# Gates of chunk 0 and norm of chunk 1 moved beside the first steps of a selective-scan kernel, with ranks projected first

**Profiler page.** The page is one execution under the profiler, slowest core; times in us unless marked ns, Lnnn a source line. Parts: engine busy times, 40 slices in busy tenths (PEclk is TensorE's granted clock), DMA queues, the critical chain, the costliest instruction groups (busy, mean ns, idle before and its releaser), DMA issues. The chain is left out here.

```text
span 1516.3 us, 14229 instructions; the slowest of 8 cores (1512.0 to 1516.3 us)
## 1 busy us (share of the span) xinstructions
PE 1224.4 (81%) x4082; PEld 369.3 (24%) x4082; DVE 1307.9 (86%) x1063; ACT 954.3 (63%) x1343; POOL 1249.2 (82%) x554
## 2 busy tenths in 40 slices
PE   3689998789888878888878888788878887755986
PEld 1122222222222222222222222222222222212342
DVE  2079999999999999999999999999999999713464
ACT  3557675668566857685678576867675654314574
POOL 3069899989999999999999999999999999712252
PEclk9769999998999999998999999999999999956997
DMA  6345556656665656655565566555646564210000
GB/s 166 79 113 136 139 125 113 148 135 139 123 149 133 142 117 148 142 132 125 139 149 125 134 143 152 123 134 134 159 115 140 129 154 110 48 34 25 1 1 21
DMA packets 93260, 177.17 MB, mean 117 GB/s; under 512 B 19737, under 2 KB 21117, under 8 KB 93054
## 3 DMA queue, kind: packets, MB, share of 16 engines
q1 hardware_dynamic: 93182, 176.26, 50.6%
HBM read 121.14 MB, written 4.65 MB: 83 GB/s over the span
## 5 line engine op out<-in xcount | busy, mean ns | idle before, releaser
L937 POOL TENSOR_TENSOR hs<-hs,c_all 128x1536 f32<-128x1536 f32 x256 | 879.1, 3440 | 55.5 <-DVE hs L861 43.5
L861 DVE TENSOR_TENSOR_SCAN hs<-decay,drive 128x1024 f32<-128x1024 f32 (+1 forms) x352 | 687.3, 1975 | 0.0
L686 ACT ACTIVATE decay<-dd,a_neg 128x504 f32<-128x504 f32 x608 | 396.0, 706 | 262.3 <-DVE hs L861 248.1
L854 DVE TENSOR_TENSOR drive<-dd,b_bank 128x1024 f32<-128x1024 f32 (+1 forms) x352 | 370.0, 1076 | 34.2 <-PE b_bank L500 17.1
L514 PE MATMUL y_a<-hs,fold 128*64 128x512 f32 x1024 | 300.3, 655 | 12.1 <-POOL hs L937 10.8
L485 PE MATMUL y_a<-zeros 128*128 128x512 bf16 x928 | 245.8, 403 | 0.0
L952 POOL TENSOR_TENSOR drive_c<-dd,b_all 128x512 f32<-128x512 f32 x160 | 203.2, 1270 | 4.6 <-issue 4.5
L861 DVE TENSOR_TENSOR_SCAN hs<-second,drive_c 128x512 f32<-128x512 f32 x160 | 194.4, 1215 | 1.6 <-POOL drive_c L952 0.8
L686 ACT ACTIVATE second<-dd,a_neg 128x504 f32<-128x504 f32 x160 | 107.9, 674 | 63.7 <-DVE hs L861 63.7
L557 PE MATMUL work<-pad,w_tap 97*128 97x512 f32 x270 | 136.4, 636 | 2.9 <-POOL pad L961 2.9
L514 PE MATMUL y_b<-hs,fold 128*64 128x512 f32 x512 | 137.6, 617 | 0.0
(11 more groups left out here) (195 smaller groups left out, 1092.1 us busy)
## 6 DMA issues: line engine op xcount, KB each, us to landing
c_all<-crow_scratch SPq DMA_DIRECT2D x512, 128.0 KB, 4.5
dd<-stage SPq DMA_DIRECT2D x192, 256.0 KB, 5.9
b_all<-crow_scratch SPq DMA_DIRECT2D x320, 128.0 KB, 4.5
ysq<-crow_scratch SPq DMA_DIRECT2D x42, 64.0 KB
crow_scratch<-proj SPq DMA_DIRECT2D x8, 256.0 KB, 2.1
image<-in_x SPq DMA_DIRECT2D x4, 384.0 KB, 7.4
act_scratch<-hs SPq DMA_DIRECT2D x1, 1536.0 KB, 8.1
hact<-act_scratch SPq DMA_DIRECT2D x8, 192.0 KB, 3.1
```

What stands on the lines that cost most here:

```text
L686: i = act.activation(dst[:, :, lo:hi], src[:, :, lo:hi], ACT.Exp, scale=a_neg[:, k, t, n:n + 1])
L854: dve.tensor_tensor(drive[:, tiles, :], dd[:, place_no(c, k) % PLACES, tiles, 1, :], b_bank[:, :].rearrange("p (o t) -> p o t", o=1).broad ...
L861: dve.tensor_tensor_scan(dst, dec, drv, 0.0, ALU.mult, ALU.add).then_inc(done, 1)
L937: pool.tensor_tensor(r, r, c_all[:, at(c, NS, s) % CRING, :].rearrange("p (o t) -> p o t", o=1).broadcast_to([128, TILES, T]), ALU.mult).t ...
```

**Timings so far.**

- time, median of 3 runs: 1518.36 us (1518.29 to 1519.02)
- profiled execution: 1518.07 us, span 1516.3 us
- VectorE busy: 1307.9 us (86%)
- GpSimd busy: 1249.2 us (82%)
- TensorE busy: 1224.4 us (81%)
- ScalarE busy: 954.3 us (63%)
- first drive product of the scan: 81.33 us from the span's start

**Reference program.**

```python
def _ss2d(xh, ...):                       # xh is the layer-normed input
    xz = xh @ in_proj_w
    xc, z = jnp.split(xz, 2, axis=-1)     # z: the gate
    xc = conv_general_dilated(xc, conv_w, (1, 1), ((1, 1), (1, 1)), feature_group_count=DN)
    xc = silu(xc + conv_b)
    xs = ...                              # four directions of xc
    x_dbl = einsum('bkdl,kcd->bkcl', xs, x_proj_w)
    dts, Bs, Cs = x_dbl[:, :, :DT_R], x_dbl[:, :, DT_R:DT_R + N], x_dbl[:, :, DT_R + N:]
    delta = softplus(einsum('bkrl,kdr->bkdl', dts, dt_w) + dt_b)
    A = -exp(A_logs)
    # the scan: h = h * exp(delta * A) + (delta * u) * B;  y = sum_n h * C
    y = _ln(sum of the four directions)
    return (y * silu(z)) @ out_proj_w
```

**Patch.**

- The gates of chunk 0 and the norm of chunk 1 leave START and become parts beside steps 0 to 2 (FIRST_OF, which holds for chunk 0 alone). Delta units 2 and 3 and convolution A of chunk 1 take other steps there.
- In START the ranks (input of the delta units) are projected ahead of B and C, the second into the bank `second`. Twelve fill matmuls on zeros stand ahead of the ranks.
- ScalarE does the mean's activations of chunk 0 between the SiLUs of chunks 3 and 4 of the image, and the decay rates after the norm. The SiLU table is loaded once for both convolutions and the softplus table once for units 0 and 1, which use two banks.
- The copies of a unit of the second kind signal one semaphore for each half, and a direction waits for its own half.

```diff
-START = [("prep", 0, n) for n in (MEAN, VAR, CONV_A, CONV_B, PROJ, RANK)] + [("dt", 0, 0), ("dt", 0, 1)] + [
-    ("prep", 0, GATE_A), ("prep", 0, GATE_B), ("prep", 1, MEAN), ("prep", 1, VAR)]
+START = [("prep", 0, n) for n in (MEAN, VAR, CONV_A, CONV_B, RANK, PROJ)] + [("dt", 0, 0), ("dt", 0, 1)]
+FIRST_OF = {
+    "tensor": {
+        ("gate", GATE_A): (0,), ("gate", GATE_B): (1,), ("norm", MEAN): (1,), ("norm", VAR): (2,), ("dt", 2): (2,), ("dt", 3): (3,),
+        ("prep", CONV_A): (4, 5, 6, 7),
+    },
+    "scalar": {
+        ("gate", GATE_A): (0,), ("gate", GATE_B): (1,), ("norm", MEAN): (1,), ("norm", VAR): (2,), ("dt", 2): (2,), ("dt", 3): (3,),
+        ("prep", CONV_A): (8,),
+    },
+    "vector": {},
+    "gpsimd": {("norm", VAR): (2,), ("dt", 2): (3,), ("dt", 3): (4,)},
+    "sync": {},
+}
...
+WARM = 12
+MEAN_AT = 3
...
-        copied = [sem(f"unit{v}_copied") for v in range(NV)]
+        copied = [[sem(f"unit{v}_copied{half}") for half in range(1 + kind)] for v, (_, kind) in enumerate(DELTAS)]
...
-            return second if c == 0 and n in (CONV_B, RANK) else work
+            return second if c == 0 and n in (CONV_B, PROJ) else work
+        def unit_bank(c, v):
+            return second if c == 0 and v == 1 else work
+        def shared_ready(e, c, k):
+            e.wait_ge(copied[DELTAS.index((k // 2 * 2, 1))][k % 2], at(c, COPIES // 2, COPIES // 2))
...
-            def fill(n):
+            def fill(n, bank=y_a, alone=False):
...
-                    if not (which or c):
+                    if which and not c:
                         pe.wait_ge(const_in, 16 * NCONST)
-                    if not which:
+                        fill(WARM, bank=b_bank, alone=True)
+                    if which != bool(c):
                         pe.wait_ge(prep_act, at(c, PA, act_silu(1)))
...
+            def activate():
+                for c in range(CHUNKS):
+                    act.activation(acted[:, c, :]..., ACT.Silu, scale=scale[:, :], bias=shift[:, :]).then_inc(acted_done, 1)
+                    if c == MEAN_AT:
+                        prep(0, MEAN, 0)
+                act.preload_act_table_set("natural_log_exp_and_others")
...
+                    if not c:
+                        decay_rates()
+                        act.preload_act_table_set("silu_and_others")
...
-                act.preload_act_table_set("silu_and_others")
+                if c or i > 1:
+                    act.preload_act_table_set("silu_and_others")
...
+                    if not c:
+                        act.preload_act_table_set("softplus")
...
-                act.preload_act_table_set("softplus")
-                act.activation(stage[:, v % STAGES, 0, :], work[:, :], ACT.Softplus).then_inc(dt_act, 1)
-                act.preload_act_table_set("natural_log_exp_and_others")
+                if c or v >= 2:
+                    act.preload_act_table_set("softplus")
+                act.activation(stage[:, v % STAGES, 0, :], unit_bank(c, v)[:, :], ACT.Softplus).then_inc(dt_act, 1)
+                if c or v:
+                    act.preload_act_table_set("natural_log_exp_and_others")
```

More of the change, by code:

```diff
@@ L109, with placed @@
 }
-PARTS = {engine: sorted(((step, what, n, part) for (what, n), steps in places.items() for part, step in enumerate(steps) if step is not None),
-                        key=lambda place: place[0]) for engine, places in STEPS_OF.items()}
-START = [("prep", 0, n) for n in (MEAN, VAR, CONV_A, CONV_B, PROJ, RANK)] + [("dt", 0, 0), ("dt", 0, 1)] + [
-    ("prep", 0, GATE_A), ("prep", 0, GATE_B), ("prep", 1, MEAN), ("prep", 1, VAR)]
+START = [("prep", 0, n) for n in (MEAN, VAR, CONV_A, CONV_B, RANK, PROJ)] + [("dt", 0, 0), ("dt", 0, 1)]
[12 more added lines that the diff above has]
+}
+def placed(places):
+    return sorted(((step, what, n, part) for (what, n), steps in places.items() for part, step in enumerate(steps) if step is not None),
+                  key=lambda place: place[0])
+PARTS = {engine: placed(places) for engine, places in STEPS_OF.items()}
+FIRST = {engine: placed(FIRST_OF[engine] | {key: steps for key, steps in places.items() if key not in FIRST_OF[engine]})
+         for engine, places in STEPS_OF.items()}
 def pooled_no(c, s):
@@ L134, in chunk_of @@
         return c + 1
+    if what == "gate":
+        return c
+    if what == "norm":
+        return c + 1
     return c + 2 if n in (MEAN, VAR) else c + 1
 OWN, KEEP, ROOM = 7.5, 15, 20
+WARM = 12
+MEAN_AT = 3
 PASSES = {("prep", RANK): 8, ("prep", PROJ): 8, ("post", 0): 8, ("post", 1): 8, ("post", 2): 16}
@@ L151, in fills @@
     for s in range(NS):
-        work = left + OWN + sum(passes(what, n, part) for step, what, n, part in PARTS["tensor"]
+        work = left + OWN + sum(passes(what, n, part) for step, what, n, part in (PARTS if c else FIRST)["tensor"]
                                 if step == s and 0 <= chunk_of(c, what, n) < chunks)
@@ L266, in space_block @@
         unit_seen = sem("unit_seen")
-        copied = [sem(f"unit{v}_copied") for v in range(NV)]
+        copied = [[sem(f"unit{v}_copied{half}") for half in range(1 + kind)] for v, (_, kind) in enumerate(DELTAS)]
         ACT_SQ, ACT_CENT, ACT_LN, ACT_RSTD = 1, 2, 3, 4
         act_silu = lambda i: (6, 8, 11, 12)[i]
-        ACT_PROJ, ACT_RANK = 9, 10
+        act_proj, act_rank = (lambda c: 9 if c else 10), (lambda c: 10 if c else 9)
+        full_no = lambda c, n: n + 1 if c or n not in (PROJ, RANK) else PROJ + RANK + 1 - n
         PA = 12
@@ L292, in bank_of, with stage_read @@
         def bank_of(c, n):
-            return second if c == 0 and n in (CONV_B, RANK) else work
+            return second if c == 0 and n in (CONV_B, PROJ) else work
+        def unit_bank(c, v):
+            return second if c == 0 and v == 1 else work
         def unit_ready(e, c, k):
-            for v in (DELTAS.index((k, 0)), DELTAS.index((k // 2 * 2, 1))):
-                e.wait_ge(copied[v], at(c, COPIES, COPIES))
+            e.wait_ge(copied[DELTAS.index((k, 0))][0], at(c, COPIES, COPIES))
+            shared_ready(e, c, k)
+        def shared_ready(e, c, k):
+            e.wait_ge(copied[DELTAS.index((k // 2 * 2, 1))][k % 2], at(c, COPIES // 2, COPIES // 2))
+        def stage_read(e, c, v):
+            for done in copied[v]:
+                e.wait_ge(done, at(c, COPIES // len(copied[v]), COPIES // len(copied[v])))
         def step_done(e, count):
@@ L306, in run @@
         def run(name, main, work_part, start=START):
-            beside = PARTS[name]
             for what, c, n in start:
@@ L314, in run @@
                     main(c, s)
-                    for step, what, n, part in beside:
+                    for step, what, n, part in (PARTS if c else FIRST)[name]:
                         if step == s and 0 <= chunk_of(c, what, n) < chunks:
@@ L318, in run @@
             main(chunks, None)
-            for step, what, n, part in beside:
+            for step, what, n, part in PARTS[name]:
                 if what == "post":
@@ L364, in store_c @@
             def store_c(c):
-                sp.wait_ge(prep_act, at(c, PA, ACT_PROJ))
+                sp.wait_ge(prep_act, at(c, PA, act_proj(c)))
                 if c >= 2:
@@ L417, in copy_unit @@
                         sp.dma_start(dd[dst * DB:(dst + 1) * DB, place_no(c, to) % PLACES, tile, :, :],
-                                     stage[half * DB:(half + 1) * DB, v % STAGES, :, :]).then_inc(copied[v], 16)
+                                     stage[half * DB:(half + 1) * DB, v % STAGES, :, :]).then_inc(copied[v][half * kind], 16)
             sp.wait_ge(acted_done, CHUNKS)
@@ L479, in main @@
                     choose_b(c + 1, 0)
-            def fill(n):
+            def fill(n, bank=y_a, alone=False):
                 nothing = zeros[:, 0:1]
                 for _ in range(n):
-                    pe.matmul(y_a[:, :], nothing.broadcast_to([128, 128]), nothing.broadcast_to([128, T]), start=False, stop=False,
+                    pe.matmul(bank[:, :], nothing.broadcast_to([128, 128]), nothing.broadcast_to([128, T]), start=alone, stop=alone,
                               skip_group_check=True)
@@ L492, in choose_b @@
                 if s == 0:
-                    pe.wait_ge(prep_act, at(c, PA, ACT_PROJ))
+                    pe.wait_ge(prep_act, at(c, PA, act_proj(c)))
                 if c:
@@ L569, in prep @@
                     which = int(n == RANK)
-                    take_bank(prep_act, at(c, PA, ACT_RANK if which else ACT_PROJ), bank=bank)
-                    if not (which or c):
+                    take_bank(prep_act, at(c, PA, (act_rank if which else act_proj)(c)), bank=bank)
+                    if which and not c:
                         pe.wait_ge(const_in, 16 * NCONST)
-                    if not which:
+                        fill(WARM, bank=b_bank, alone=True)
+                    if which != bool(c):
                         pe.wait_ge(prep_act, at(c, PA, act_silu(1)))
@@ L585, in dt @@
```

(51 more changed lines are left out.)

**Predicted.** The prediction took a serial prologue to bound the kernel where the change acts, with VectorE nearly full behind it. From 1518.4 us, 15.6 gained and 4.8 paid back gave 1507.6; it predicted 1507.5 us, range 1502 to 1513.

**After the run.** The edit saved 0.71% of the run time.

The changed kernel takes 0.9929 of the time of the kernel before (95% interval 0.9912 to 0.9947). Its median is 1510.52 us, against 1521.56 us for the kernel before over all its runs, those beside the changed kernel included. It is faster by 0.7%; the interval leaves 8 to 13 us. The profiled execution took 1509.6 us, with a span of 1507.0 us on the page (1518.07 and 1516.3 us before).

The account below looks back on a forecast made before the run.

Parts of the forecast that it names:

- The wait for b_bank: Before the first drive product: VectorE idles 14.65 us for TensorE's b_bank matmul, queued behind gates and norm.
- The prologue's terms: Ahead of the first drive: savings in norm and table load, less fills, bring the dts activation from 58.07 to near 52 us.
- The norm: In the prologue: the mean's two activations, at 24.36 us behind table load and decay rates, go between the SiLUs; 2.8 us.
- The SiLU table load between the two convolutions: In the prologue: conv B's SiLU loses its 1.28 us load.
- The activation that ends the ranks: In the prologue: the dts activation of 58.07 us comes near 52 us, as ranks come first.
- the twelve fills: In the prologue: they cost about 1.2 us, but TensorE stays fast.
- The two softplus: In the prologue: the first ends near 55.5 us, the second 1 us later.
- The copies: Before the first drive: it needs six of eight; the sixth issues near 60.9 us and lands 4.7 us later, at 65.6.
- The payback: Steps 3, 4, 5 wait about 1.7, 4.1, 0.5 us; the kernel before lost 1.5 there; 4.8 us back.
- The part of the slow clock: First steps: granted clock 0.50, with b_bank matmuls queued behind round trips sharing one bank and ScalarE; part of the payback.
- The feared way to a slower kernel: Round trips paid whole under the slow clock, 13.3 us, plus some 5 us in step 8: 1521 us; chance of slower 0.03.
- The shift reaches the end whole: Behind the first scan: stages run VectorE nearly full, so a shift of the first scan should reach the end whole.

Follow-up runs that it names:

- the move alone: Kernel before with only gates of chunk 0 and norm of chunk 1 (with delta units 2, 3, convolution A) moved beside the first steps: 0.9997 of before.
- the shorter prologue alone: Changed kernel with gates of chunk 0 and norm of chunk 1 put back ahead of the first step: 0.9953 of before, median 1514.52 us.

**Why the prediction was right.**

The forecast was 1507.5 us, from 15.6 us gained at the first drive product and 4.8 us paid back in steps 0 to 5. Measured was 0.9929 of the time before, which on the 1518.4 us it started from is 1507.6 us (the median over all the runs is 1510.5 us, when the kernel before has 1521.6). The interval of the ratio allows 1505.0 to 1510.4 us, so that the two agree to a tenth is luck. In the traces the net of 10.8 us was 9.3 us at step 6 and 8.9 at the last step, as means of the eight cores. The first drive product was forecast for 65.7 us and came at 65.42 us on the same core, where it had been at 81.33. That core was the latest of the eight before, so the mean gained 14.7 us and not 15.6.

The main cause of the outcome: a serial prologue kept VectorE from starting, and it starts 14.7 us earlier (79.4 to 64.7 us, mean of the eight cores), of which the first steps give back 5.4 us (they take 36.4 us and not 31.0). The scan behind it keeps VectorE nearly full, so the shift stays: 9.3 us ahead at step 6, 8.9 at the last step.

Point by point:

- **The wait for b_bank, the matmul that spreads B, ahead of the first drive product was the thing to remove.** Right, but not alone. Before, VectorE idled 14.65 us for that matmul, queued behind gates and norm. In the changed kernel the first drive waits for a copy into dd. But two delays lay one over the other: with the move alone on the kernel before, the copies became the limit at 72.9 us; with the shorter prologue alone, b_bank stayed the limit, at 70.6 us. Both were needed for 64.7.
- **The prologue's terms.** The norm was to win 2.8 us: the product that ends it starts at 25.87 us (core 2) and not 28.97 (core 5 before), but the whole trace runs some 1.0 us earlier on that core (the copy to w_aug at 17.54 us against 18.55), so it won about 2.1. The SiLU table load between the two convolutions is gone, 1.28 us. The activation that ends the ranks was forecast near 52 us and started at 51.66 us on the core the forecast was read from. TensorE stood 0.8 us longer for the twelve fills (activations done at 46.73, projections from 47.55; 1.2 forecast), and ran both projections at a granted clock of 1.00. The two softplus started 1.05 us apart (1 forecast). The page "ScalarE: Activation LUTs" of the Trainium skill, section "What ACT_TABLE_LOAD costs", gives a load of about 1283 ns and a drain of about 1380 ns beside it; the trace of the changed kernel agrees with the first (1283 ns a load, the mean of line L808) and shows no such drain: the load at 71.32 us began as the SiLU before it ended (70.71 us, 0.60 long), and the next activation started at 72.62.
- **The copies: sixth of eight, 4.7 us after its issue.** Right in form. On the core shown, eight copies issue in 7.24 us from 54.11, so the sixth is issued near 58.6 us (54.11 + 5 x 0.905), and ScalarE's decays begin at 63.34, 4.7 us later. When both halves of a unit of two directions were awaited instead of the one that is read, the first drive came 2.6 us later (one run).
- **The payback.** Right in place and nearly in size. Forecast were waits of 1.7, 4.1 and 0.5 us in steps 3, 4 and 5; measured were 1.82, 4.17 and 1.01 on the core shown, and 0.98 to 1.61 in step 5 over the eight. Less the wait of the kernel before, 4.8 us was forecast, and 5.4 us measured over all cores. The forecast put the wait before at 1.5 us; its trace has 2.1 in the mean and on the core that was read (1.76 in step 4, 0.34 in step 5). What made the wait is the order of TensorE's queue together with its clock: variance, unit 2 and their turns with ScalarE through one bank ahead of step 4's b_bank, each pair of matmuls some 2.0 us long. When the same parts were spread, mean to step 2, variance to 3, units 2 and 3 to 4 and 5, steps 0 to 5 took 31.5 us, and step 4 waited 0.27 us at the same slow clock. So the order is shown to matter by a run. But the same kernel was 8 us behind at step 32: unit 2 then missed step 8, which waited 5.96 us for it, and steps 10 and 11 waited another 4.17 and 3.28 us for b_bank, at a clock that had fallen again.
- **The part of the slow clock.** The prediction named it beside the queue. The granted clock was 0.50 through these steps. With 42 fills (matmuls on zeros) before the second b_bank matmul and 5 in each of steps 1 to 3 it was 0.95, 0.67 and 0.80 from 60 to 70, 70 to 80 and 80 to 95 us on one core, and steps 0 to 5 took 1.6 us less in the mean, none of it left at step 32. That does not make the clock a small cause: the fills stand in the same queue and cost time (2.3 us ahead of step 4's b_bank). In that one kernel step 4 waited 3.23 us on six cores and 5.6 on the two whose clock was slow there. How the 5.4 us divide between order and clock stays open. With gates and norm ahead of the first step the clock's part is plain: fills there brought the first drive 4.0 us forward and cut steps 0 to 5 from 33.2 to 30.6 us. The page "TensorE: Matmul & The Clock Gate" of the Trainium skill, section "HAM oscillation — how this bites in real kernels", says that waits between bursts of matmuls drop TensorE to the half clock again; the trace of the changed kernel agrees: the granted clock was 1.00 from 48 to 54 us, while TensorE was busy, and 0.50 from 56 to 65 us, while it idled 10.57 us ahead of the b_bank matmul issued in step 0, and still 0.50 in the steps behind.
- **The feared way to a slower kernel**, 13.3 us paid whole and some 5 us at step 8, where SiLU A and unit 4 meet. It did not come: steps 6 and 7 took 9.68 us in both kernels, and steps 8 and 9 took 9.84 us against 9.68.
- **The shift reaches the end whole.** Nearly: 9.3 us at step 6, 8.9 at the last step. Between the two, single cores of either kernel lose up to some 4 us at odd places (1199.7 to 1204.0 us from step 6 to the last before, 1199.9 to 1204.3 after). Their cause was not looked into.

What stays open: how the gain divides among norm order, SiLU table, ranks first and fills within the shorter prologue, as no run took them apart; how the payback divides between the order of the queue and the clock; and whether the move is worth having at all once the clock is kept up, since put back with fills the kernel ran at 0.9907 (0.9882 to 0.9932) against 0.9929 (0.9912 to 0.9947).

**What to carry to other kernels.**

Work moved out of a prologue into the first steps of a pipeline is won only up to the next thing the prologue waits for, and is paid again where its round trips stand ahead of the step's own matmul in an in-order queue: the move alone won 6.5 us at the first step and kept 1.1 us. So count the round trips per step, and the deadline of each part, before placing them; one trip to a step was cheap here (0.27 us where two had cost 4.17), and the part that slid past its deadline, with the slow clock behind it, cost more than the crowd had. And shorten the chain first: the shorter prologue alone gave 6.5 of the 9.3 us at step 6 (4.4 of 8.9 at the last step) and put nothing beside the steps.

**What the runs showed of the hardware.**

In the kernel before, the same program took 29.0 us for steps 0 to 5 on one core and 35.3 us on another of the same execution. Windows of the kernel before, core 3 (29.0 us) and then core 4 (35.3 us); the third column from the end is the granted clock:

```profile
90.00:95.00 5.00, 5.00 (x12) 1.46 (x12) 5.00 (x4) 1.45 (x3) 5.00 (x4) 0.95 0.64 183
...
90.00:95.00 5.00, 5.00 (x7) 1.39 (x6) 5.00 (x5) 1.97 (x4) 5.00 (x3) 0.50 0.49 150
...
100.00:105.00 5.00, 5.00 (x6) 1.22 (x5) 3.35 (x3) 0.94 (x2) 3.49 (x2) 0.50 0.38 113
```

TensorE was busy in all of them, and VectorE short of work in the last. The time at which the granted clock rose differed by over 10 us among cores that do the same work. With gates and norm ahead of the first step and fills between them the eight cores lay between 30.2 and 30.9 us. So matmuls on zeros in TensorE's idle time bought not only 6.6 us at step 6, but also an even start.

The same queue at two clocks can be seen in step 10, where the parts stand in the same order in the changed kernel and in the one with its parts spread. At a granted clock of 1.00 unit 4's matmul to the end of b_bank took 5.02 us, four fills among it, and VectorE waited 0.07 us. At 0.50 and without fills it took 7.98 us, and VectorE waited 4.17 us; some 1.1 us of that is that the SiLU ahead of unit 4 came later there.
